# Two-layer graph kernel: halved loads for one tile more, queue shares moved, two W quarters and one bank of exponentials a tile later

**Profile.** How to read it: one execution, slowest core, us unless ns; L and a number is a source line. 1 busy time by engine, 2 the same in 40 slices (tenths; PEclk the granted TensorE clock), 3 DMA queues, 4 the chain that set the end, 5 groups by cost and what they waited for, 6 DMA issues and landing times.

```text
span 140.7 us, 3937 instructions
## 1 busy us (share of the span) xinstructions
PE 125.0 (89%) x1598; PEld 111.7 (79%) x1598; DVE 104.0 (74%) x207; ACT 53.5 (38%) x158; POOL 74.8 (53%) x76
## 2 busy tenths in 40 slices
PE   5767998969999999999999997997979999999910
PEld 5656987958899999999999994775769998877810
DVE  0266657389999998999779998848788975745362
ACT  3110320286576221102164169999293000252210
POOL 6997699999300029005949529889998000100010
PEclk9999999999999999999999999999999999999995
DMA  4999999999999999999999999999990000000003
GB/s 91 257 276 320 343 260 342 332 345 347 350 348 348 336 301 349 347 337 347 349 348 347 346 348 346 345 347 351 346 282 20 5 0 5 0 0 0 0 0 112
DMA packets 36554, 34.71 MB, mean 247 GB/s; under 512 B 3360, under 2 KB 36328, under 8 KB 36536
## 3 DMA queue, kind: packets, MB, share of 16 engines
q1 hardware_dynamic: 18262, 17.54, 41.4%
q10 hardware_dynamic: 17730, 16.82, 39.2%
q0 software_dynamic: 544, 0.12, 0.5%
HBM read 34.06 MB, written 0.39 MB: 245 GB/s over the span
## 4 chain that ended last, share of the span: by engine, by line
PE 46%; DMA 25%; issue 12%; DVE 6%; ACTq 5%; ACT 3%; POOLq 0%; POOL 0%; DVEq 0%
PE acc L924 31%; DMA raw<-in_L_gnn_wo 10%; DMA raw<-in_L_gnn_wk 10%; PE misc L1029 8%; DMA raw<-in_L_gnn_wq 6%; DVE wt L651 3%; ACTq L333 2%; ACTq L308 2%; ACTq L323 2%; PE wide L980 1%; PE acc L1070 1%; PE misc L996 1%; DVE small L720 1%; PE misc L949 1%; ACT wa_prod L531 1%
## 5 line engine op out<-in xcount | busy, mean ns | idle before, releaser
L651 DVE STREAM_TRANSPOSE wt<-raw 128x1024 f32<-128x1024 f32 x56 | 66.7, 1223 | 16.5 <-DMA raw<-in_L_gnn_wq 7.1
L924 PE MATMUL acc<-xT,wt 128*64 128x96 f32 (+1 forms) x576 | 40.5, 258 | 4.0 <-DVE wt L651 3.7
L924 PEld LDWEIGHTS acc<-xT,wt 128*64 128x64 f32 (+1 forms) x576 | 38.1, 155 | 6.8 <-DVE wt L651 3.3
L455 POOL TENSOR_TENSOR wa_prod<-gat_w_sb,gat_a_all 128x1024 f32<-128x1024 f32 x10 | 21.6, 2182 | 14.3 <-DMA gat_w_sb<-in_L_gnn_W 8.3
L938 PE MATMUL wide<-wt,vT 128*96 128x256 f32 x64 | 14.7, 383 | 1.7 <-ACT vT L513 1.0
L476 POOL TENSOR_TENSOR small<-small 96x1 f32<-96x1 f32 x2 | 1.1, 568 | 27.0 <-DVE small L724 27.0
L938 PEld LDWEIGHTS wide<-wt,vT 128*96 128x96 f32 x64 | 10.1, 163 | 5.4 <-ACT vT L513 1.4
L924 PE MATMUL acc<-kT,wt 128*64 128x96 f32 (+1 forms) x192 | 13.2, 257 | 0.0
L924 PE MATMUL acc<-qT,wt 128*64 128x96 f32 (+1 forms) x192 | 13.1, 258 | 0.0
L924 PEld LDWEIGHTS acc<-qT,wt 128*64 128x64 f32 (+1 forms) x192 | 12.6, 155 | 0.4
L924 PEld LDWEIGHTS acc<-kT,wt 128*64 128x64 f32 (+1 forms) x192 | 12.6, 155 | 0.3
(11 more groups left out here) (172 smaller groups left out, 172.4 us busy)
## 6 DMA issues: line engine op xcount, KB each, us to landing
raw<-in_L_gnn_wq SPq DMA_DIRECT2D x17, 128.0 KB, 8.2
raw<-in_L_gnn_wiq SPq DMA_DIRECT2D x8, 256.0 KB, 10.7
raw<-in_L_gnn_wiq ACTq DMA_DIRECT2D x8, 256.0 KB, 11.0
raw<-in_L_gnn_wik SPq DMA_DIRECT2D x8, 256.0 KB, 11.1
raw<-in_L_gnn_wik ACTq DMA_DIRECT2D x8, 256.0 KB, 10.1
gat_w_sb<-in_L_gnn_W SPq DMA_DIRECT2D x16, 128.0 KB, 9.5
gat_w_sb<-in_L_gnn_W ACTq DMA_DIRECT2D x16, 128.0 KB, 9.2
raw<-in_L_gnn_wv SPq DMA_DIRECT2D x8, 256.0 KB, 10.7
```

The lines of the kernel that those rows point to most:

```text
L455: nc.gpsimd.tensor_tensor(rooms[turn % 3], w_cols[:, k, :], gat_a_all[:, side, :], ALU.mult).then_inc(wa_prod_ready, 1)
L651: nc.vector.transpose(o, i).then_inc(wt_ready, 1)
L924: last = nc.tensor.matmul(acc[turn % 2][c:c + cols, j * N:(j + 1) * N], wt[:, slot, at:at + cols], rhs[:, k, :], start=(k == 0), stop=(k = ...
```

**Starting point.**

| what | value |
| --- | --- |
| time, median of 3 runs | 142.35 us (141.67 to 142.82) |
| the profiled execution's own time | 142.43 us |
| its span | 140.7 us |
| TensorE (matmul) busy | 125.0 us, 89% |
| VectorE busy | 104.0 us, 74% |
| GpSimd busy | 74.8 us, 53% |
| ScalarE busy | 53.5 us, 38% |
| DMA in 24 slices of 3.5 us, from 21 to 105 us | 282 to 351 GB/s, 19 of them at 342 or more |
| share of the chain that ended last: TensorE, DMA | 46%, 25% |
| bytes of SyncE's and ScalarE's queues | 17.54 and 16.82 MB |

**Reference program.**

```
q = x @ wq.T + bq;  k = x @ wk.T + bk;  v = x @ wv.T + bv
q2, k2, v2 = (q @ wiq.T + biq), (k @ wik.T + bik), (v @ wiv.T + biv)   # 16 heads of 64
scores = einsum('hnd,hmd->hnm', q2, k2) / 8 + mask                      # mask from the edges
out = einsum('hnm,hmd->hnd', softmax(scores), v2) @ wo.T + bo
x = layernorm(x + out)
h = x @ W;  al = h @ a_l;  ar = h @ a_r
e = exp(-leaky_relu(al[src] + ar[dst], 0.1))
h_prime = segment_sum(e * h[dst], src) / (segment_sum(e, src) + 1e-5)
x = layernorm(x + elu(h_prime))
```

**Modification.** Tile 5 is loaded in halves as well (`HALVED_LOADS` 6), with two semaphores of its own. SyncE takes three bands in place of two of tile 4's second half (128 KB more), and one in place of two of tile 27 (256 KB less); ScalarE takes the others. `W`'s third quarter is loaded behind tile 22 and its fourth behind tile 23, in both queues. ScalarE takes the first bank's exponentials behind the evacuation of tile 19 instead of ahead of it.

```diff
--- before.py
+++ after.py
@@ -66,8 +66,8 @@
     BANDED_OUT = (T_WQ, T_WK, T_WV, T_WO)
 
     W_UNITS = tuple(range(TILES, TILES + 4))
-    UNITS = (*range(13), W_UNITS[0], 13, 14, 15, W_UNITS[1], *range(16, 22), W_UNITS[2], 22, W_UNITS[3],
-             *range(23, TILES))
+    UNITS = (*range(13), W_UNITS[0], 13, 14, 15, W_UNITS[1], *range(16, 23), W_UNITS[2], 23, W_UNITS[3],
+             *range(24, TILES))
 
     BANK_ORDER = (0, 2, 1, 3)
 
@@ -85,13 +85,14 @@
 
     MASK_AT = (18, 20, 21, 22)
 
-    HALVED_LOADS = 5
+    HALVED_LOADS = 6
     X_ROWS = 56
-    SP_MORE = {(3, 1): 2}
+    SP_MORE = {(3, 1): 2, (4, 1): 2}
+    SP_FEWER = (27,)
 
     LOADS_AT = {0: (5,), 1: (6,), 2: (7,), 3: (8, 9), 4: (10,), 5: (11,), 6: (12,), 7: (W_UNITS[0],), 8: (13,), 9: (14,),
-                10: (15,), 11: (W_UNITS[1],), 12: (16, 17), 13: (18,), 14: (19, 20), 15: (21,), 16: (W_UNITS[2],),
-                17: (22, W_UNITS[3]), 18: (23,), 19: (24,)}
+                10: (15,), 11: (W_UNITS[1],), 12: (16, 17), 13: (18,), 14: (19, 20), 15: (21,), 16: (22,),
+                17: (W_UNITS[2], 23), 18: (W_UNITS[3],), 19: (24,)}
 
     EVEN_BANDS, ODD_BANDS = (0, 1), (2, 3)
 
@@ -335,7 +336,10 @@
 
         def load(queue, unit, bands):
 
-            if unit < TILES:
+            if unit < HALVED_LOADS:
+                for j in range(2):
+                    load_half(queue, unit, j, half_bands(unit, j)[1])
+            elif unit < TILES:
                 load_bands(queue, unit, bands)
             else:
                 load_gat_w(queue, unit - TILES, bands)
@@ -349,7 +353,7 @@
                 for j in range(2):
                     load_half(sp, tile, j, half_bands(tile, j)[0])
             for unit in UNITS[HALVED_LOADS:]:
-                load(sp, unit, EVEN_BANDS)
+                load(sp, unit, EVEN_BANDS[0:1] if unit in SP_FEWER else EVEN_BANDS)
             for half in range(2):
                 sp.wait_ge(final_ready, half + 1)
                 cols = OUT_PARTS[half]
@@ -494,7 +498,7 @@
                 act.wait_ge(xT_psum, g + 1)
                 nc.scalar.activation(xT[:, 4 * g:4 * g + 4, :], misc[g][:, 0:4 * N].rearrange(
                     "p (c n) -> p c n", c=4), ACT.Copy).then_inc(xT_ready, 1)
-            for tile in range(2, HALVED_LOADS):
+            for tile in range(2, HALVED_LOADS - 1):
                 for j in range(2):
                     load_half(act, tile, j, half_bands(tile, j)[1])
             act.wait_ge(bias_psum, 1)
@@ -576,8 +580,7 @@
                     link(nc.scalar.activation(etw_a[:, :], etw_a[:, :], ACT.Exp))
                     nc.scalar.activation(etw_a[:, :], etw_a[:, :], ACT.Ln, bias=1.0).then_inc(etw_ln, 1)
                 add_up(SUMS_AT.get(tile, ()))
-                if tile == 18:
-                    exps(0)
+            exps(0)
             exps(2)
             add_up((6,))
             exps(1)
@@ -586,7 +589,7 @@
             evacuate_v2(0)
             load(act, T_WO + 2, ODD_BANDS)
             exps(3)
-            load(act, T_WO + 3, ODD_BANDS)
+            load(act, T_WO + 3, EVEN_BANDS[1:2] + ODD_BANDS)
             add_up((8,))
             evacuate_probsT((0, 2))
             add_up((9, 10))
```

**Effect.** Slower: a run takes 2.1% more time than it did.

The changed kernel takes 145.32 us (median, 144.76 to 147.4) against 142.3 us before, a ratio of 1.0211 with a 95% interval of 1.0168 to 1.0254: slower by about 3.0 us. The 147.4 us is a run in the chip's slower state, and the ratio leaves it out. The profiled execution's span is 143.0 us against 140.7.

What follows compares the result with a forecast made beforehand. It took the DMA queues to bound the kernel from 21 to 105 us. The projection 0.4 us later against loads 0.7 us sooner summed to -0.3 to -0.4 us: 141.9 us, range 140.6 to 143.2.

Steps and rivals of the forecast that it cites:

- the credit of 0.7 us: Late loads: ScalarE's queue carries 128 KB less, so W and tile 24 land 0.7 us sooner, at half of 347 GB/s.
- The late part: Tile 23 lands ahead of W's last quarter, W is complete about 94.8 us instead of 91.9, and the projection starts 0.4 us later.
- The way to a slower kernel that the prediction named: W's last quarter gains nothing from the queues, GpSimd's turns hold ScalarE and the projection back by 1.2 us; then 143.6 us.
- The front: Tile 5 in halves spares up to 1.2 us of TensorE's wait; some 0.6 us is left by tile 8, swallowed by late tiles.
- The exponentials behind tile 19's evacuation: Moving them there takes away TensorE's wait of 0.97 us at 87.84 us, which ends in a later wait for DMA.
- the rate nearly flat from 21 us on: The DMA queues run nearly flat from 21 to 105 us and bound the kernel, no byte added or taken away.

Runs made afterwards that it cites:

- the late part alone: Kernel before with W's last two quarters a tile later, first bank's exponentials behind tile 19's evacuation, one SyncE band of tile 27 given to ScalarE: 142.68 us, ratio 1.0044.

**Why the prediction was wrong.**

**The main cause** is the one edit that the prediction took for a small gain: for tile 4's second half SyncE's queue loads three of the four bands of 32 partitions instead of two. Alone, this third band makes the kernel before slower by a ratio of 1.0209 (1.0154 to 1.0264), as much as the whole change; taken out of the change, it leaves a ratio of 1.0035 (1.0001 to 1.0069).

**The step that failed** is the credit of 0.7 us. The prediction said that ScalarE's queue carries 128 KB less, and that `W` and tile 24 therefore land 0.7 us sooner, reckoned at half of 347 GB/s. The runs show a loss in its place: with the third band taken out of the change, `W` was complete at 94.83 us and tile 24 landed at 97.94; with it, at 96.22 and 100.52, 1.4 and 2.6 us later. The prediction took the 347 GB/s as the rate of the engines whatever the queues write, and put at nothing what SyncE's queue pays for the 128 KB that it takes over. The runs show two rates. While SyncE writes partitions 0 to 63 and ScalarE partitions 64 to 127, the two move 345 to 350 GB/s in most stretches. With the two queues' sides exchanged for one half tile, at equal shares, they moved 229 GB/s from 20 to 22 us and 243 from 22 to 25, where the kernel before has 321 and 345. And SyncE's queue nearly alone, on its own side, moved 213 GB/s; whether its side or a limit of one queue holds it there, no run tells apart. A third band sends SyncE to partitions 64 to 95, the side that ScalarE writes. The Trainium skill, "SBUF — State Buffer", section "Door 1: The DMA port swizzle", says that partitions 0 to 63 reach the same 8 of SBUF's 16 DMA ports as 0 to 31 do, that 64 to 127 reach the other 8, and that 8 ports carry about 218 GB/s. The traces agree in kind: the slow stretches of 2 to 3 us with both queues at work lie between 229 and 280 GB/s, above that figure. That the ports are the reason is this page's account. The runs show that it matters which bands the queues move together; since the edits moved each band's source columns along with its partitions, that the writing side is the cause is not shown by a run alone.

**How 128 KB come to cost 2 to 3 us.** First the dip itself: with the third band, 256 GB/s in place of 345 from 22 to 25 us, about 0.8 us. Then a later one, in which a queue runs dry. In the changed kernel it lies between 48 and 52 us: 301 GB/s, with 0.69 MB on SyncE's queue and 0.51 on ScalarE's, where without the third band the rate is 347, another 0.5 us. From 20 to 100 us the third band cost the changed kernel 0.57 MB (27.09 against 27.66), 1.6 us of transfer at 347 GB/s. Against the kernel before only 1.0 us shows, because that kernel has a dry stretch of its own there (297 GB/s). With the third band alone on the kernel before, the dry stretch comes sooner: 277 GB/s from 44 to 48 us where it had been 347, and 26.91 MB from 20 to 100 us against 27.44, 1.5 us of transfer; tile 24 landed 2.1 us later. ScalarE starts its loads between the evacuations of TensorE's tiles, which the first dip had delayed, and has 128 KB less ahead of it, so its queue empties sooner; that this is why it ran dry is argued from the order of the program, not tried by itself. With the sides exchanged at equal shares there was no dry stretch from 44 to 52 us (349 and 342 GB/s), and the ratio was 1.0155. For the rest there is an estimate: with the third band alone the part of tile 24 that comes last in the chain of waits is SyncE's, where in the kernel before it was ScalarE's, and SyncE's queue now has 128 KB more ahead of it, 0.7 us at half of 347 GB/s. In the changed kernel the part of `W` that comes last is SyncE's as well.

**The late part was forecast about right.** The prediction had `W` complete at 94.8 us and the projection 0.4 us later from the waits for GpSimd. With the late part alone `W` was complete at 94.92 us, the projection started 0.17 us later, and the kernel took 142.68 us, a ratio of 1.0044. In the changed kernel the lost transfer moved `W` to 96.2 us. TensorE waited 1.83 us, its clock was at 0.50 from 102 to 105 us, one half tile's products took 2.99 us instead of 1.97, and the projection started 2.34 us later, which is the loss of the profiled span. The clock's fall is a part of that span's loss and not a condition of it: one of the changed kernel's other runs had a mean clock of 0.990, as the profile of the kernel before, and took 145.53 us, the profiled one at 0.975 took 144.76. The way to a slower kernel that the prediction named, with `W` complete late and GpSimd's turns holding the projection back by 1.2 us, is the chain that ended last; its size was too small, by the lost transfer and the clock. Yet it is not the cause by itself. With ScalarE's evacuations put ahead of its sums this wait fell to 0.15 us, and the kernel still took 144.98 us: tile 24 came late too, at 100.92 us, and the clock fell behind the wait for it.

**The front was forecast right but for the band.** Halving tile 5 was to spare up to 1.2 us there and leave 0.6 us by tile 8, which the late tiles would swallow. In the changed kernel without the third band, tile 5's products started at 28.34 us instead of 29.75 and tile 8's at 40.13 instead of 41.29, 1.2 us left where 0.6 had been expected; the time was 142.75 us, so nothing of it reached the end. The exponentials behind tile 19's evacuation cut the wait there from 0.97 us of TensorE to 0.26 us of its weight loads in the changed kernel; that did not reach the end either.

**What the page before already showed.** One slice of it stands at 260 GB/s between 343 and 342, with the engines as busy as in its neighbours; from 18 to 20 us the rate is 232. That is about where the kernel before has its only third band in flight, of tile 3's second half, which VectorE took at 21.90 us. The prediction called the rate nearly flat from 21 us on and did not ask what this slice was. It looks like the price of one such band, and the edit adds a second; no run took tile 3's third band away, so this is argued, not shown. What stays open is why one band of 128 KB slows both queues for over 2 us, in which each moves some 0.3 MB.

**What to carry to other kernels.**

Before a load is moved from one queue to another to even out their bytes, look at which partitions each queue writes at that time: two queues that kept to opposite halves of the partitions moved 347 GB/s here, and with their halves exchanged for one load 229 to 243. A slice in which the DMA engines are fully busy but slow, with equal packets on both queues, is a sign of that; a slice with unequal packets is a queue that has run dry, and the rate fell as far there. And where two waits end close together behind the same late transfers, taking one away only shows the other.

**What was new about the hardware.**

- The rate depends on which 32-partition bands the two queues load at a time: 345 to 350 GB/s with each on its own half of the partitions, 229 to 280 in stretches in which a band is on the other queue, 213 with one queue nearly alone on its half. The engines' busy share hardly tells (1.12 to 1.15 in the slow stretches with both queues at work, 1.09 to 1.12 where the rate is 320 GB/s or more).
- The granted clock fell to 0.50, the 1.2 GHz level, behind a wait of TensorE of 1.83 us in the changed kernel, and not behind one of 2.26 us in the same kernel without the third band. The length of one wait does not tell whether it falls, and it differs between runs of one kernel: without the third band two of ten runs had a mean clock of 0.973 and 0.975 and took 143.6 and 143.48 us, the profiled one 0.995 and 142.5. What the fall cost in the changed kernel is 1.0 us on 8 matmuls that took 2.99 us instead of 1.97.
